# Order of weight loads, routing, additions and one product in a fused Mamba and mixture-of-experts kernel

**Profile.** One profiled execution on the slowest core, in us unless ns is written; L12 is line 12 of the kernel. 1 busy time (PEld: TensorE's weight loads), 2 busy tenths in 40 slices (PEclk: granted clock), 3 DMA queues, 4 the chain that ended last, 5 costly groups with the idle time before them and its releaser, 6 DMA issues.

```text
span 1627.0 us, 19738 instructions
## 1 busy us (share of the span) xinstructions
PE 1421.6 (87%) x5560; PEld 812.0 (50%) x5560; DVE 1319.7 (81%) x1929; ACT 872.3 (54%) x1583; POOL 1170.2 (72%) x764
## 2 busy tenths in 40 slices
PE   5889988988988879889889886749999999999992
PEld 2334434434434334334344323338789999966652
DVE  7999999999999999999999999934553455566664
ACT  5747648648648536585575644416354444424343
POOL 1576766666666648889889876987677737777774
PEclk9999999999999989999999988979999999999996
DMA  6232332332332314242232221386667767633332
GB/s 198 105 101 106 112 129 102 111 123 106 113 116 107 125 44 149 88 156 101 85 114 87 101 80 70 116 283 176 190 194 210 205 166 206 182 90 98 91 103 73
DMA packets 172504, 207.80 MB, mean 128 GB/s; under 512 B 17650, under 2 KB 137202, under 8 KB 163698
## 3 DMA queue, kind: packets, MB, share of 16 engines
q1 hardware_dynamic: 154002, 169.28, 32.6%
q0 software_dynamic: 16384, 33.59, 7.0%
q10 hardware_dynamic: 2016, 3.67, 0.7%
HBM read 129.40 MB, written 77.07 MB: 127 GB/s over the span
## 4 chain that ended last, share of the span: by engine, by line
POOL 29%; PE 24%; issue 23%; ACT 12%; DVE 10%; SPq 1%; DMA 1%; POOLq 0%; DVEq 0%; ACTq 0%
POOL ARENA L1378 11%; POOL rows L1448 9%; POOL xs_scratch L370 6%; ACT ARENA L1173 5%; PE RB L964 5%; DVE RB L1502 4%; PE RB L988 4%; PE PAB L964 3%; PE Y L765 3%; DVE ARENA L1508 2%; PE Y L955 2%; PE Y L977 2%; PE PAB L696 2%; PE PAB L706 1%; ACT xn L1089 1%
## 5 line engine op out<-in xcount | busy, mean ns | idle before, releaser
L1378 POOL TENSOR_TENSOR ARENA<-ARENA 128x2048 f32<-128x2048 f32 x128 | 580.1, 4532 | 206.2 <-DVE ARENA L1508 204.9
L1508 DVE TENSOR_TENSOR_SCAN ARENA<-ARENA,RB 128x1024 f32<-128x1024 f32 x256 | 585.4, 2287 | 9.7 <-DVE RB L1502 0.9
L765 PE MATMUL Y<-ARENA,idf 128*128 128x512 f32 x1024 | 494.5, 606 | 15.2 <-POOL ARENA L1378 15.1
L1173 ACT ACTIVATE ARENA<-dl,Aneg 128x510 f32<-128x510 f32 x512 | 337.3, 709 | 227.6 <-DVE ARENA L1508 226.4
L1448 POOL DMA_INDIRECT rows<-ys_scratch,IDX x256 | 244.6, 956 | 107.7 <-issue 81.1
L1502 DVE TENSOR_TENSOR RB<-xc,RB 128x1024 f32<-128x1024 f32 x256 | 309.5, 1209 | 0.0
L765 PEld LDWEIGHTS Y<-ARENA,idf 128*128 128x128 f32 x1024 | 195.1, 194 | 193.3 <-issue 146.5
L746 PE MATMUL RB<-bcs,selb 96*128 96x512 bf16 x512 | 157.5, 390 | 110.9 <-DVE ARENA L1508 108.0
L746 PEld LDWEIGHTS RB<-bcs,selb 96*128 96x128 bf16 x512 | 39.3, 98 | 285.1 <-DVE ARENA L1508 202.1
L370 POOL DMA_INDIRECT xs_scratch<-stage,IDX x144 | 142.2, 988 | 37.7 <-issue 37.7
L370 POOL DMA_INDIRECT xs_scratch<-hsb,IDX x112 | 110.0, 982 | 39.7 <-issue 33.5
(11 more groups left out here) (172 smaller groups left out, 1953.6 us busy)
## 6 DMA issues: line engine op xcount, KB each, us to landing
ARENA<-c_scratch SPq DMA_DIRECT2D x64, 1024.0 KB, 4.7
xs_scratch<-zrow SPq DMA_DIRECT2D x88, 256.0 KB, 6.7
xg<-xs_scratch SPq DMA_DIRECT2D x88, 256.0 KB, 3.6
ys_scratch<-yo SPq DMA_DIRECT2D x88, 256.0 KB
xn_scratch<-xn SPq DMA_DIRECT2D x16, 256.0 KB, 2.4
xn2T_scratch<-xn2T SPq DMA_DIRECT2D x16, 256.0 KB, 2.1
ARENA<-in_gate_upT SPq DMA_DIRECT2D x2, 2048.0 KB, 9.4
rows<-ys_scratch,IDX POOLq DMA_INDIRECT x256
```

The source lines that it names most:

```text
L765: t = pe.matmul(Y[h][:], idf[:], state[k % H_RING][:, i * UT:(i + 1) * UT], start=False, stop=p == NPAIR - 1 and i == NP2 - 1)
L1173: t = act.activation(a[:, i, :, 1:SEQ], dl[:, u % 2, h, :, 1:SEQ], ACT.Exp, scale=Aneg[:, h, n:n + 1])
L1378: pool.tensor_tensor(state_pair[p % (H_RING // NH)], state_pair[p % (H_RING // NH)], Cq[n % CQ_RING][:, at_c:at_c + CW].unsqueeze(1).to_br ...
L1508: dve.tensor_tensor_scan(state[k % H_RING], decay[k % A_RING], RB[k % 2][:], 0.0, ALU.mult, ALU.add).then_inc(s_scan, 1)
```

**Old kernel.**

| what | value |
|---|---|
| median of 3 runs | 1627.71 us (1624.52 to 1628.99) |
| the profiled execution, its span | 1628.8 us, 1627.0 us |
| busy: TensorE, VectorE, ScalarE, GpSimd | 1421.6, 1319.7, 872.3, 1170.2 us |
| 690 to 930 us (scan): VectorE and GpSimd busy | 230.26 and 218.55 of 240 us |
| 1072 to 1092 us: TensorE busy, granted clock | 3.20 of 20 us, 0.71 |
| 1092 to 1165 us: TensorE busy, granted clock | 69.53 of 73 us, 0.94 |
| GpSimd's scatters (line 370) waited for the indices (line 1657) | 5.9 us, once |
| GpSimd's gathers (line 1448) waited for additions (line 1827) | 26.6 us in 3 waits, the longest 25.1 us |
| GpSimd's gathers: xcount, mean of one | x256, 956 ns busy, and 81.1 us of issue between them |

**Task.**

```python
x = x + layernorm(mamba(layernorm(x)))        # x: 32 sequences of 256 tokens, 128 wide
x = x + layernorm(moe(layernorm(x)))

def mamba(x):                                 # 256 inner channels, 16 states
    x_inner, z = split(x @ W_in.T)
    x_conv = silu(depthwise_causal_conv(x_inner, w_conv, b_conv))
    delta, Bm, Cm = split(x_conv @ W_x.T)
    delta = softplus(delta @ W_dt.T + b_dt)
    A = -exp(A_log)
    # over time: state = exp(delta * A) * state + Bm * x_conv;  y = sum(state * Cm) + x_conv * D
    return (y * silu(z)) @ W_out.T

def moe(x):                                   # 32 experts, 4 picked for each token
    scores = softmax(x @ router_w.T + router_bias)
    topk_scores, topk_idx = top_k(scores, 4)  # scores then normalized to sum 1
    h = silu(x @ gate_w[e].T) * (x @ up_w[e].T)
    out = sum over the 4 picked e of score * (h @ down_w[e].T)
    return out + (silu(x @ sgate_w.T) * (x @ sup_w.T)) @ sdown_w.T
```

**Modification.** The routing of a part comes after the sixth chunk of its unit, not the tenth; the scatters of its first unit then begin in the same unit, at its third product, and not with the next unit. Staging loads and the expert weights change their order, with a semaphore of its own (`s_dw`) for the down weights, which TensorE now waits for at the third group. The last product by C moves from GpSimd to VectorE (`last_times_c`). The register loads of expert numbers move in part into the scan. The additions of gathered rows get other groups and chunks.

```diff
-ROUTE_CHUNK = 10
-SCATTERED_IN_SCAN = 9
+ROUTE_CHUNK = 6
+FIRST_SLOT = 2
+STAGED = 9
-NUMBERS_AT = (12, 13)
+NUMBERS_AT = (12, 13, 15)
+NUMBERS_A_BODY = 11
+NUMBERS = [(q, n) for q in range(NPART) for n in range(REGISTERS[q])]
+LOADED_IN_SCAN = NUMBERS[:min(NUMBERS_A_BODY * len(NUMBERS_AT), sum(REGISTERS[:2]))]
+LAST_NUMBERS = FIRST_GROUP[-1] - 20
...
-def scatter_body(v):
-    return ROUTE_AT[PART_OF[v]] + 1 + v - PARTS[PART_OF[v]][0]
+def scatter_slot(v):
+    return ROUTE_AT[PART_OF[v]] * NPAIR + FIRST_SLOT + (v - PARTS[PART_OF[v]][0]) * NPAIR
...
             def add_group(v):
-                return 55 + 58 * v // 10
+                return 54 + 63 * v // 11
             def add_chunk(v):
-                return 2 + 15 * (v - ADDED_IN_GROUPS) // 2
+                return 1 + 77 * (v - ADDED_IN_GROUPS) // 10
...
                 sp.wait_ge(s_cm, UNITS * NPAIR - 2)
-                weights_in(WD[:, 0:NE // 2, :], downT[:, 0:NE // 2, :], s_ew)
+                weights_in(WD[:, 0:NE // 2, :], downT[:, 0:NE // 2, :], s_dw)
                 sp.wait_ge(s_sum, UNITS * NCH - NCH // 4)
                 weights_in(WGU[:, NE // 2:NE, :], gate_upT[:, NE // 2:NE, :], s_ew)
-                load_stage(sp, SCATTERED_IN_SCAN - 1)
                 sp.wait_ge(s_scan, UNITS * NCH)
                 weights_in(WGU[:, 0:NE // 2, :], gate_upT[:, 0:NE // 2, :], s_ew)
-                for v in range(SCATTERED_IN_SCAN, last - 1):
+                sp.wait_ge(s_cm, UNITS * NPAIR - 1)
+                sp.wait_ge(s_cl, 1)
+                weights_in(WD[:, NE // 2:NE, :], downT[:, NE // 2:NE, :], s_dw)
+                logits_out(last - 2)
+                for v in range(STAGED, last - 1):
                     load_stage(sp, v)
-                logits_out(last - 2)
-                sp.wait_ge(s_cm, UNITS * NPAIR)
-                weights_in(WD[:, NE // 2:NE, :], downT[:, NE // 2:NE, :], s_ew)
...
                 sum_states(last, 13)
+                pe.wait_ge(s_cl, 1)
                 sum_states(last, 14)
                 sum_states(last, 15)
...
-                pe.wait_ge(s_teo, 16 * last_part)
-                pe.wait_ge(s_ew, 64)
+                pe.wait_ge(s_ew, 32)
                 for g in range(ALL_GROUPS):
-                    numbers(1, g, g + 1)
...
+                    if g in LOADED_IN_GROUPS:
+                        one_number(*LOADED_IN_GROUPS[g])
                     gate_up(g)
...
+                    if g == 2:
+                        pe.wait_ge(s_dw, 32)
                     if g >= 2:
                         down(g - 2)
...
                 def times_c(u, p):
-                    if not has(u):
+                    if not has(u) or u == UNITS - 1 and p == NPAIR - 1:
                         return
...
                 def scatter_some(u, p):
-                    for v in range(SCATTERED_IN_SCAN):
-                        if scatter_body(v) == u:
-                            if p == 0 and v == PARTS[PART_OF[v]][0]:
-                                pool.wait_ge(s_idx, PART_OF[v] + 1)
-                                pool.wait_ge(s_zero[PART_OF[v]], 16 * GROUPS[PART_OF[v]])
-                            scatter_rows(pool, v, p * NL // NPAIR, (p + 1) * NL // NPAIR)
+                    for v in range(STAGED):
+                        n = u * NPAIR + p - scatter_slot(v)
+                        if 0 <= n < NPAIR:
+                            if n == 0:
+                                part_routed(v)
+                            scatter_rows(pool, v, n * NL // NPAIR, (n + 1) * NL // NPAIR)
...
+                def last_times_c():
+                    p, n = NPAIR - 1, UNITS * NQ - 1
+                    dve.wait_ge(s_scan, UNITS * NCH)
+                    dve.wait_ge(s_cq[n % CQ_RING], 16 * (n // CQ_RING + 1))
+                    both = state_pair[p % (H_RING // NH)]
+                    at_c = p * NP2 % QN * UT
+                    dve.tensor_tensor(both, both, Cq[n % CQ_RING][:, at_c:at_c + CW].unsqueeze(1).to_broadcast([P, NH, CW]),
+                                      ALU.mult).then_inc(s_cl, 1)
...
                     mark_picks(u)
                     chunk(u, ROUTE_CHUNK - 1)
+                    route(u)
+                    for k in range(ROUTE_CHUNK, 10):
+                        chunk(u, k)
                     first_rest(u + 1)
-                    route(u)
-                    for k in range(ROUTE_CHUNK, 13):
+                    for k in range(10, 13):
                         chunk(u, k)
```

More of the change, by code:

```diff
@@ L61 @@
 FIRST_REGISTER = [sum(REGISTERS[:q]) for q in range(NPART)]
-NUMBERS_AT = (12, 13)
+NUMBERS_AT = (12, 13, 15)
[3 more added lines that the diff above has]
+LAST_NUMBERS = FIRST_GROUP[-1] - 20
+LOADED_IN_GROUPS = {}
+for _q, _n in NUMBERS[len(LOADED_IN_SCAN):]:
+    LOADED_IN_GROUPS[LAST_NUMBERS + _n if _q == NPART - 1 else len(LOADED_IN_GROUPS)] = (_q, _n)
 EXP_LN = "natural_log_exp_and_others"
@@ L117, in mamba_moe_kernel @@
         s_teo = sem("s_teo")
-        s_ew, s_sw = sem("s_ew"), sem("s_sw")
+        s_ew, s_dw, s_sw = sem("s_ew"), sem("s_dw"), sem("s_sw")
         def scattered(v):
@@ L309, in mamba_moe_kernel @@
             s_exp, s_scan = msem("s_exp"), msem("s_scan")
-            s_cm, s_sum = msem("s_cm"), msem("s_sum")
+            s_cm, s_cl, s_sum = msem("s_cm"), msem("s_cl"), msem("s_sum")
             s_yg, s_po, s_raw = msem("s_yg"), msem("s_po"), msem("s_raw")
@@ L343, in counts_at @@
                 return [[at[:, half * UT:half * UT + W] for half in range(2)] for at in RB]
-            s_late = [msem(f"s_late{i}") for i in range(UNITS - SCATTERED_IN_SCAN)]
+            s_late = [msem(f"s_late{i}") for i in range(UNITS - STAGED)]
             late_stage = [hsb[i // HST][:, i % HST, :].rearrange("p (j d) -> p j d", d=DM)
-                          for i in range(UNITS - SCATTERED_IN_SCAN)]
+                          for i in range(UNITS - STAGED)]
             def stage_of(v):
-                return stage[v % 2][:] if v < SCATTERED_IN_SCAN else late_stage[v - SCATTERED_IN_SCAN]
+                return stage[v % 2][:] if v < STAGED else late_stage[v - STAGED]
             def load_stage(eng, v):
                 eng.wait_ge(s_stx, 16 * (v + 1))
-                if v >= SCATTERED_IN_SCAN:
-                    eng.dma_start(stage_of(v), unit_rows(xn2_dram, v)).then_inc(s_late[v - SCATTERED_IN_SCAN], 16)
+                if v >= STAGED:
+                    eng.dma_start(stage_of(v), unit_rows(xn2_dram, v)).then_inc(s_late[v - STAGED], 16)
                     return
@@ L363, in scatter_rows @@
                 if first == 0:
-                    if v >= SCATTERED_IN_SCAN:
-                        pool.wait_ge(s_late[v - SCATTERED_IN_SCAN], 16)
+                    if v >= STAGED:
+                        pool.wait_ge(s_late[v - STAGED], 16)
                     else:
@@ L526, in stage_in @@
                 def stage_in(u):
-                    for v in range(SCATTERED_IN_SCAN):
-                        if scatter_body(v) == u + 1:
+                    for v in range(STAGED):
+                        if scatter_slot(v) // NPAIR == u + 1:
                             load_stage(sp, v)
@@ L628, in _, with one_number @@
                 packed = {}
+                def one_number(q, n):
+                    if n == 0:
+                        pe.wait_ge(s_teo, 16 * (q + 1))
+                    numbers(q, n, n + 1)
                 def numbers(q, first, end):
@@ L762, in sum_states @@
                     p, h = k // NH, k % NH
-                    pe.wait_ge(s_cm, u * NPAIR + p + 1)
+                    pe.wait_ge(s_cm, min(u * NPAIR + p + 1, UNITS * NPAIR - 1))
                     for i in range(NP2):
@@ L839, in early_numbers @@
                     if u in NUMBERS_AT:
[L840 to L843, removed]
+                        at = NUMBERS_AT.index(u) * NUMBERS_A_BODY + i
+                        if at < len(LOADED_IN_SCAN):
+                            one_number(*LOADED_IN_SCAN[at])
                 def body(u):
@@ L861, in body @@
                         combine_delta()
+                    count_picks(u)
                     broadcast(u, 6)
@@ L878, in body @@
                     project_delta(u + 1, 0)
-                    count_picks(u)
                     broadcast(u, 10)
@@ L1397, in scatter_some, with part_routed @@
                 def scatter_some(u, p):
-                    for v in range(SCATTERED_IN_SCAN):
-                        if scatter_body(v) == u:
-                            if p == 0 and v == PARTS[PART_OF[v]][0]:
-                                pool.wait_ge(s_idx, PART_OF[v] + 1)
-                                pool.wait_ge(s_zero[PART_OF[v]], 16 * GROUPS[PART_OF[v]])
-                            scatter_rows(pool, v, p * NL // NPAIR, (p + 1) * NL // NPAIR)
+                    for v in range(STAGED):
+                        n = u * NPAIR + p - scatter_slot(v)
+                        if 0 <= n < NPAIR:
+                            if n == 0:
```

(11 more changed lines are left out.)

**Estimate beforehand.** VectorE was taken to bound the scan and GpSimd's gathers to set the end. An earlier group start, 17 us, plus one group, 3.5 us, made 20 us: 1607 us forecast, 1597 to 1619 holding it 8 times in 10.

**Effect.** The kernel now needs 1.2% less time.

The kernel takes 1609.47 us (median of 4 runs, 1606.73 to 1610.04) beside 1628.07 us before on the same chip: 18.6 us less by the medians. The measured ratio is 0.9878 with a 95% interval of 0.9865 to 0.9892, which would be 19.9 us. The profiled execution took 1606.73 us, the fastest of the four, and its span is 1604.9 us, 22.1 us less than the span before.

A forecast was written before the change was run, and what follows sets the result against it.

The forecast's parts named there:

- The start of the groups: Between last scan and experts: gate weights issued earlier, landing near 1073 us; groups begin near 1075, not 1092.06: 17 us won.
- Which addition sets the end: GpSimd's gathers run back to back after unit 4's addition at 1404.01 us; it moves two groups, one counted: 3.5 us.
- GpSimd's own gain: Twelve scatters moved into the scan and one product less: swallowed by a longer wait for the last part's indices.
- The way to the other side: GpSimd paces the scan with scatters in its last two units; scan ends 20 to 25 us later, 1633 us; slower: 0.04.

**Why the prediction was right, and where a step of it failed.**

It forecast 1607 us, 20 us faster (its sum, 17 + 3.5, is 20.5), and the kernel took 1609.47 us, 18.6 us less than the kernel before it and a ratio of 0.9878. The main cause is the order in which the weights of the experts are issued, and that the first two groups no longer wait for the down weights: with that alone put into the kernel before, the time fell from 1631.34 to 1614.1 us, 17.2 us. The parts overlap and their gains do not add up: with this order and the earlier routing both put back in the kernel after, 11.2 us of its gain remained.

- **The start of the groups: right.** The prediction said that the first gate half needs nothing but the last scan and stands in the queue behind a staging load that waits for scatters, and that the groups would start near 1075 us, 17 us earlier. They start at 1076.23 us, 15.8 us earlier, when the gate weights land at 1074.78; 1.1 us of the difference is the scan's end, which came at 1062.58 and not at 1061.48 us. The Trainium skill, page "DMA: Bandwidth & Descriptors", section "Anatomy of one DMA — SWDGE (gpsimd) path", says that the DMA engines never wait on a semaphore: any wait is taken by the issuing sequencer ahead of dispatch. The trace of the kernel before agrees: the gate half whose own condition was met at 1061.48 us was issued at 1071.47, right after the staging load ahead of it. With the old order and the old routing both put back in the kernel after, it was issued at 1068.84 us, the groups started at 1087.47, and the kernel took 1618.16 us beside 1607.05 for the whole change on the same chip.

- **Which addition sets the end: incomplete.** The prediction took the addition of unit 4, the fifth unit, at 1404.01 us for the release from which gathers run back to back. That addition moves by two groups, and the prediction counted one, 3.5 us, as the unit before it must have been gathered too. The release is real, but GpSimd waits only 1.21 us for it in the kernel before:

```profile
1405.84 0.94 POOL L1448 DMA_INDIRECT rows<-ys_scratch,IDX  x1 [1.21 <-DVE SH L1827]
```

What holds the gathers is an earlier wait: 25.14 us for the first unit's additions, until 1324.93 us. From there GpSimd waits only 1.5 us more in all until its last gather at 1611.21 (26.6 us in three waits, less this one). After the change it resumes at 1303.11 us, and the later addition, which moves by one group more, is not waited for any longer. Both releases had to move: had only the first come earlier, the gathers would have waited for the second instead, which is argued from the program's order. That one group was the right count is in part luck: it was taken for a unit whose wait was short, without looking at the first unit, whose additions move by just one group.

- **GpSimd's own gain: right that it is swallowed, wrong where.** The prediction said that the twelve scatters moved into the scan would be lost in a longer wait for the last part's indices. That wait is not longer: 4.67 us after the scan beside 5.89 before, because GpSimd and the indices both come 17 to 18 us earlier. The gain is lost one step later, in the 21.66 us that the gathers wait for additions. With the routing and the scatters put back that wait fell to 12.03 us, the release stayed (1303.40 us), and the kernel took 1607.8 us, ratio 0.9849, so nothing was lost.

- **A term that was missing.** From the first group to the release it takes 232.9 us before and 226.9 after, 6.0 us less where the prediction counted 3.5. One group is 4.0 us of this (VectorE's product in the last group ahead of the release before comes at 1321.85 us, the one ahead of it at 1317.83); with the additions alone put back, 3.9 us of it came back, although the first group was faster in that run, so that the release came only 2.5 us later, at 1305.59 us, and the time (1611.42 us, ratio 0.9885) cannot tell it from nothing. Of the other 2.0 us, 1.7 arise in the fifteenth group. TensorE's gate products there, before and after:

```profile
1157.05 2.90 PE L964 MATMUL RB<-ARENA,xgT 128*128 x8
```

```profile
1140.08 1.89 PE L977 MATMUL RB<-ARENA,xgT 128*128 x8
```

From 1155 to 1160 us the granted clock of the kernel before was 0.66, so part of the time at 1.2 GHz, after TensorE had been busy for 14.99 of 15 us; in the kernel after it was 1.00, the 2.4 GHz level, from 1135 to 1144 us. Such a slow group stands in one other trace, with the down weights put back behind the staging loads, and in none of the other six; that the change removed it is not shown. From VectorE's product in the first group to that in the 24th it takes 97.5 us before and 95.4 after, which leaves 0.5 us there for the register loads that moved into the scan and all else. In the profiled runs the parts add up: 15.8 + 4.0 + 2.0 = 21.8 us for the release. The profiled run after was the fastest of its four, so the medians show less, 18.6 us.

- **The way to the other side** did not come about: with scatters in the last two units the last scan ends 1.1 us later and not 20 to 25. Runs with the routing at the tenth chunk had their last scan start between 1058.00 and 1059.19 us, runs with it at the sixth between 1059.71 and 1060.29; whether that is a cost of the change the times do not settle.

**What to carry to other kernels.**

In a queue that takes its waits in order, look for the transfer whose own condition was met long before its issue, and ask which wait ahead of it delayed it; put what the next stage starts with first, and what an engine needs only after a long string of other work last. Where a chain runs through many equal pieces of one engine, look for the long wait ahead of them: its release is the time to move, and what only brings that engine to this wait earlier gained nothing here. Then look at the short waits behind it, as their releases have to move along. When two parts of a change remove the same wait, undo both: with both undone the time rose by 11.1 us, with one alone by some 4 to 6 us by the ratios, and with the other alone not at all.

**What the runs showed of the hardware.**

Issuing a load took long while large loads were under way. Five staging loads of 256 KB took the synchronization engine 11.89 us to issue behind the weights in the kernel after, and one of them 7.23 us in the run with the down weights put back behind them, although none of the five waited for data. In the run with the weight order alone changed, five took 4.08 us from 1074.38 us on, about when the gate weights had landed, and a single one in the kernel after, at 1083.23 us, took 0.38 us. That the loads under way are the reason is argued from these times. In the run with the down weights put back, the last down half was issued at 1075.55 us, though what it waits for had been done at 1064.74, when VectorE's last product ended; the time between went to issuing what stands ahead of it.

VectorE's addition of the residual rows took seven times as long beside a product of GpSimd. In the timeline of the kernel before it starts behind GpSimd's last product and ends 0.55 us after it; in the kernel after, without that product, it takes 0.67 us:

```profile
1062.49 4.51 POOL L1378 TENSOR_TENSOR ARENA<-ARENA 128x2048 f32<-128x2048 f32 x1
1062.87 4.68 DVE L1569 TENSOR_TENSOR X<-X,mo 128x512 f32<-128x512 f32 x1
```

```profile
1066.31 0.67 DVE L1594 TENSOR_TENSOR X<-X,mo 128x512 f32<-128x512 f32 x1
```

The Trainium skill, page "SBUF — State Buffer", section "Who interferes with whom", says that a VectorE instruction with two inputs in this memory contends with a GpSimd instruction that reads it, and that the ports which the two share are an exclusive lock. The trace agrees, with 4.68 beside 0.67 us. Two scans of the kernel before, which take one input from the other memory (`RB`, in PSUM), took 2.29 us each: the one at 1055.75 us wholly beside GpSimd's product, the one at 1059.19 mostly behind it. The blocked addition moved no end here: with the weight order alone changed the addition still took 4.69 us, and the groups started at 1074.76 us.
